# Folded keys of layer 3 as three rounded 32-bit products of high and low parts

## What was changed

From the third pair of batches on (`PARTED_FROM = 2`), each product M_h^T ctx^T of layer 3 is made as three float32r products added up in PSUM: low of M times high of the keys, high times low, high times high. To that end ScalarE rounds `ctxT` and the two halves of `M` to float32r in steps -1, 0 and 1 of the layer (three copies of 96 x 1024), VectorE subtracts them from the sources to make the low parts in steps 0, 1 and 2, and TensorE waits for the third before the first parted product. The parts lie in buffers of the feed-forward parts. Two semaphores are renamed and used by both.

```diff
--- before.py
+++ after.py
@@ -71,6 +71,8 @@
 FIRST, LAST = -5, 36
 NORM_STEPS = TILES + 5
 DRAIN = range(TILES - 2, TILES + 3)
+PARTED_FROM = 2
+HIGH_AT, LOW_AT = {-1: (0,), 0: (1,), 1: (2,)}, {0: (0,), 1: (1,), 2: (2,)}
 OPENING = (-5, -4, -3)
 OPENING_EXPERT = {1: {4: -5, 5: -4, 6: -3}, 2: {4: -5, 6: -4, 8: -3}}
 FOLD_EXPERT = {0: 0, 2: 1, 4: 2, 6: 3}
@@ -244,8 +246,8 @@
         self.half_added = sem("half_added")
         self.sparse_added = sem("sparse_added")
         self.rowsT_done = sem("rowsT_done")
-        self.rows_high = sem("rows_high")
-        self.rows_low = sem("rows_low")
+        self.high_made = sem("high_made")
+        self.low_made = sem("low_made")
         self.weights_copied = sem("weights_copied")
         self.slot_gu = sem("slot_gu")
         self.slot_silu = sem("slot_silu")
@@ -541,6 +543,10 @@
         stored = [s.out_stored0, s.out_stored1]
         xs_high, xs_low = (v[:, 0, :].rearrange("p (a t) -> p a t", a=2) for v in (xh, xl))
         slot_w = sb("slot_w", [P, 2, 4, P], F32R)
+        M_high, M_low = (w[:, 0:16 * D].rearrange("p (h d) -> p h d", d=D) for w in (w_high, w_low))
+        keys_high, keys_low = (v.rearrange("p a t -> p (a t)") for v in (xh, xl))
+        parts3 = [(keys_high[0:DC, :], keys_low[0:DC, :], ctxT[0:DC, :])] + [
+            tuple(v[0:DC, 8 * k:8 * k + 8, :].rearrange("p h d -> p (h d)") for v in (M_high, M_low, M)) for k in range(2)]
         ffn_tiles = {1: 8, 2: 10}
         k0 = {1: 0, 2: len(DENSE[1])}
         k_end = len(DENSE[1]) + len(DENSE[2])
@@ -1103,6 +1109,12 @@
                     filled(a.halves - 1)
                     if routed:
                         route_exponential(a.l, t)
+                    if a.l == 3 and t in HIGH_AT:
+                        for n in HIGH_AT[t]:
+                            high, _, src = parts3[n]
+                            act.wait_ge(s.gu_done, k_end)
+                            act.wait_ge(s.m_evac, a.mn0 + 2)
+                            act.activation(high, src, ACT.Copy).then_inc(s.high_made, 1)
                     if a.l == 3 and t == TILES:
                         rounded_weights()
                         act.preload_act_table(ACT.Silu)
@@ -1167,7 +1179,7 @@
                     J = SLOTS * (l - 1) + j
                     act.wait_ge(s.rowsT_done, J + 1)
                     done(act, s.slot_gu, J - 2)
-                    act.activation(xs_high[:, j % 2, :], turn_bank(j), ACT.Copy).then_inc(s.rows_high, 1)
+                    act.activation(xs_high[:, j % 2, :], turn_bank(j), ACT.Copy).then_inc(s.high_made, 1)
 
                 last_route_exponential(l)
                 for d in part(l, False):
@@ -1408,6 +1420,11 @@
                         between()
                     if a.l == 0:
                         first_norm()
+                    if a.l == 3 and t in LOW_AT:
+                        for n in LOW_AT[t]:
+                            high, low, src = parts3[n]
+                            dve.wait_ge(s.high_made, 2 * SLOTS + n + 1)
+                            dve.tensor_tensor(low, src, high.bitcast(F32), ALU.subtract).then_inc(s.low_made, 1)
 
                 return step
 
@@ -1898,8 +1915,8 @@
 
                 def low(j):
                     J = SLOTS * (l - 1) + j
-                    dve.wait_ge(s.rows_high, J + 1)
-                    dve.tensor_tensor(xs_low[:, j % 2, :], turn_bank(j), xs_high[:, j % 2, :].bitcast(F32), ALU.subtract).then_inc(s.rows_low, 1)
+                    dve.wait_ge(s.high_made, J + 1)
+                    dve.tensor_tensor(xs_low[:, j % 2, :], turn_bank(j), xs_high[:, j % 2, :].bitcast(F32), ALU.subtract).then_inc(s.low_made, 1)
 
                 def slot_product(j):
                     J = SLOTS * (l - 1) + j
@@ -2285,6 +2302,17 @@
                                     pe.wait_ge(s.ctxT_evac, 2)
                             else:
                                 done(pe, s.g_evac, a.gfill0 + 2 * a.halves * pair + kk - 1)
+                            if a.l == 3 and pair >= PARTED_FROM:
+                                if pair == PARTED_FROM and kk == 0:
+                                    pe.wait_ge(s.low_made, 2 * SLOTS + 3)
+                                at = slice(group_at(3, pair) * P, group_at(3, pair) * P + P)
+                                for h in range(4):
+                                    out, n = GV[:, P * h:P * h + P], 4 * kk + h
+                                    mm(out, M_low[0:K, n, :], keys_high[0:K, at], stop=False)
+                                    mm(out, M_high[0:K, n, :], keys_low[0:K, at], start=False, stop=False)
+                                    ins = mm(out, M_high[0:K, n, :], keys_high[0:K, at], start=False)
+                                ins.then_inc(s.g_done, 1)
+                                return
                             for h in range(4):
                                 ins = mm(GV[:, P * h:P * h + P], M[0:K, 4 * kk + h, :], ctxT[0:K, ds(group_at(a.l, pair) * P, P)])
                             ins.then_inc(s.g_done, 1)
@@ -2494,14 +2522,14 @@
                 def turn_rows(j):
                     J = slots0 + j
                     pe.wait_ge(s.rows_loaded[J % X_RING], 16 * (J // X_RING + 1))
-                    done(pe, s.rows_low, J - 2)
+                    done(pe, s.low_made, J - 2)
                     for q in range(2):
                         ins = pe.transpose(turn_bank(j)[:, P * q:P * q + P], xs[:, J % X_RING, q, 0:D], ident[:, :])
                     ins.then_inc(s.rowsT_done, 1)
 
                 def slot_gate_up(j):
                     J = slots0 + j
-                    pe.wait_ge(s.rows_low, J + 1)
+                    pe.wait_ge(s.low_made, J + 1)
                     pe.wait_ge(s.weights_copied, 2 * J + 2)
                     if j >= 4:
                         pe.wait_ge(s.slot_hid, J - 3)
```

## What the kernel has to compute

```python
xn = layernorm(x) * ln_gamma + ln_beta
q = xn @ Wq;  k, v = split(context @ Wkv)          # context: ctx_768 (16, 64, 96)
dots = einsum('bhnd,bhmd->bhnm', q, k) * scale
dots = where(mask, dots, -inf)
out = einsum('bhnm,bhmd->bhnd', softmax(dots), v)
x = x + tanh(g_xattn[3]) * (out @ Wo + bo)
```

## Where the time went without the edit

| | before |
|---|---|
| median of 3 runs | 1142.93 us (1142.15 to 1143.61) |
| profiled execution, its own time | 1146.26 us |
| its span | 1144.5 us |
| TensorE busy (matmul) | 1048.6 us, 92% |
| TensorE weight load | 760.3 us, 66% |
| VectorE busy | 885.4 us, 77% |
| ScalarE busy | 593.1 us, 52% |
| GpSimd busy | 628.8 us, 55% |
| mean granted TensorE clock | 0.954 |

### One profiled run, no edit

The page is one execution under the profiler, slowest core; times in us unless marked ns, Lnnn a source line. Parts: engine busy times, 40 slices in busy tenths (PEclk is TensorE's granted clock), DMA queues, the critical chain, the costliest instruction groups (busy, mean ns, idle before and its releaser), DMA issues. The chain is left out here.

```text
span 1144.5 us, 23633 instructions
## 1 busy us (share of the span) xinstructions
PE 1048.6 (92%) x7372; PEld 760.3 (66%) x7372; DVE 885.4 (77%) x2332; ACT 593.1 (52%) x1234; POOL 628.8 (55%) x942
## 2 busy tenths in 40 slices
PE   7999977999998899999999998999999999999754
PEld 5666565566666679957777776678985767766623
DVE  3888856899998668677778887666766888878597
ACT  3555532666554235455555553234526666766476
POOL 2445545543255655278767767862406777787310
PEclk8999988899998799999999999999999999999985
DMA  8997020000000026500000000114600000000002
GB/s 218 389 400 305 1 84 1 1 2 2 2 28 25 31 72 162 153 17 22 22 20 19 24 22 25 33 39 109 160 10 19 20 21 22 19 16 1 1 0 74
DMA packets 71555, 74.16 MB, mean 65 GB/s; under 512 B 9866, under 2 KB 57492, under 8 KB 71316
## 3 DMA queue, kind: packets, MB, share of 16 engines
q1 hardware_dynamic: 65300, 60.13, 16.5%
q0 software_dynamic: 6144, 12.64, 3.8%
HBM read 26.97 MB, written 45.78 MB: 64 GB/s over the span
## 5 line engine op out<-in xcount | busy, mean ns | idle before, releaser
L1312 DVE TENSOR_REDUCE nmax<-S 128x16 f32<-128x1024 f32 (+1 forms) x128 | 139.3, 1088 | 77.9 <-PE S L2064 50.5
L813 POOL TENSOR_TENSOR arena<-arena,zinv 128x1024 f32<-128x1024 f32 (+1 forms) x96 | 154.9, 1614 | 63.3 <-DVE zinv L1406 62.7
L2064 PEld LDWEIGHTS OX<-arena,pT 128*128 128x128 f32 x1280 | 150.8, 192 | 45.5 <-issue 44.8
L2064 PE MATMUL OX<-arena,pT 128*128 128x128 f32 x1280 | 165.5, 281 | 5.2 <-ACT pT L1010 5.2
L1010 ACT ACTIVATE pT<-PT 128x512 f32<-128x512 f32 x224 | 123.7, 596 | 59.0 <-PE PT L2165 58.3
L1372 DVE TENSOR_TENSOR arena<-S,nmax 128x1024 f32<-128x1024 f32 (+1 forms) x128 | 135.9, 1062 | 0.3 <-PE PT L2165 0.3
L2165 PE MATMUL PT<-ident,arena 128*128 128x128 f32 x896 | 125.4, 281 | 8.6 <-POOL arena L813 8.3
L2165 PEld LDWEIGHTS PT<-ident,arena 128*128 128x128 f32 x896 | 102.7, 144 | 40.8 <-POOL arena L813 30.9
L1024 ACT ACTIVATE arena<-arena 128x1024 f32<-128x1024 f32 (+1 forms) x128 | 120.9, 945 | 16.1 <-DVE arena L1372 15.0
L756 POOL TENSOR_TENSOR inverse<-moments,eps 128x2 f32<-128x2 f32 (+1 forms) x111 | 21.8, 197 | 189.6 <-DVE moments L1367 136.3
L764 POOL TENSOR_TENSOR inverse<-inverse,neg_half 128x2 f32<-128x2 f32 (+1 forms) x148 | 99.0, 669 | 11.8 <-POOL inverse L756 0.2
(11 more groups left out here) (392 smaller groups left out, 2422.9 us busy)
## 6 DMA issues: line engine op xcount, KB each, us to landing
x_sorted<-q_in SPq DMA_DIRECT2D x37, 387.0 KB, 5.1
y_sorted<-q_in SPq DMA_DIRECT2D x37, 384.0 KB, 4.8
arena<-x_sorted SPq DMA_DIRECT2D x62, 129.0 KB, 2.5
y_sorted<-arena SPq DMA_DIRECT2D x62, 128.0 KB, 2.1
x<-in_x SPq DMA_DIRECT2D x4, 512.0 KB, 7.2
out<-x SPq DMA_DIRECT2D x8, 256.0 KB, 2.3
moe_flat<-y_sorted,pos POOLq DMA_INDIRECT x96, 2.6
moe_flat<-in_L_gate_up_T SPq DMA_DIRECT2D x1, 1280.0 KB, 7.9
```

The lines of the kernel that those rows point to most:

```text
L813: pool.tensor_tensor(pr, pr, z, ALU.mult).then_inc(s.probs_done, 1)
L1312: dve.tensor_reduce(nmax[:, p, 0:H], S[p][:, 0:W].rearrange("p (h k) -> p h k", h=H), AX.X, ALU.max, negate=True).then_inc(s.max_done, 1)
L2064: return pe.matmul(out, lhsT, rhs, start=start, stop=stop)
```

## Timing with the edit

The kernel now needs 0.72% more time.

| | before | after |
|---|---|---|
| median of 5 runs | 1142.93 us (1141.06 to 1143.65) | 1152.67 us (1148.13 to 1154.85) |
| ratio to before, 95% interval | | 1.0072 [1.0054, 1.0090] |
| profiled execution, its own time | 1146.26 us | 1148.13 us |
| its span | 1144.5 us | 1146.4 us |
| TensorE busy (matmul) | 1048.6 us | 1050.2 us |

The changed kernel is slower, by 9.7 us in the medians and by 0.54 to 0.90% in the ratio. The two profiled spans hide most of that: the run profiled before took 1146.26 us, more than any of the five in the table, while the run profiled after is the fastest of its five, and it was ahead before layer 3 began. The read of the first sorted rows of layer 1 was issued at 421.8 us in the profile before and at 417.2 us in the one after, with a granted clock of 0.74 against 0.87 in the 40 us from 360 on, where nothing was changed.

A forecast was written before the change was run, and what follows sets the result against it. TensorE was taken to bound the middle of layer 3. 96 heads at 0.117 us more (11.2 us) plus 1 us of setup made 12 us in all, so 1155 us, range 1148 to 1190 us.

The forecast's parts named there:

- The bound: Middle of layer 3: TensorE busy 40.00 of 40.00 us at full clock, so work added there lengthens the step by as much.
- The cost of a product: Folded keys, layer 3: weight load holds each rounded product at about 0.12 us, 0.36 us a head, 0.117 us more.
- The float32 product: Folded keys of layer 3 before the change: one plain float32 product a head, 0.243 us, from four taking 906.16 to 907.13.
- Nothing is hidden in a full TensorE.: Layer 3, six pairs of batches with 16 heads: the added time of all 96 heads counts in full, 11.2 us.
- The setup: Three rounding copies on ScalarE, three subtractions on VectorE, about 1.2 us each, over four tile steps: 1 us charged.
- The sum: Whole kernel: 11.2 us for 96 heads and 1 us of setup, in all 12 us, giving 1155 us; slower 0.87.
- The opposite risk: Folded keys: narrow rounded products stream at plain float32 rate, 0.243 us each, 0.73 a head, 1190 us; no separate chance.
- The way to a faster kernel: Folded keys: load hides better, product needs half of 0.12 us, head 0.18 us, 6 us back, 1138 us; faster 0.08.

## Afterwards

### Why the prediction was right, and where it was off

**The bound.** It was said that TensorE is full in the middle of layer 3 and that what is added there is paid for. That held: TensorE was busy for 40.00 of 40.00 us before and after, and the period of two tile steps went from 13.21 to 14.05 us at full granted clock.

**The cost of a product, the main cause.** It was said that the weight load of 128 columns, and not the halved streaming, holds a rounded product at about 0.12 us, so that three take 0.36 us against 0.243 us for a plain float32 product. Measured are 0.11 us for a product and 0.33 to 0.35 us for a head. The 0.12 us was the spacing of products with 256 columns; the estimate from the durations of the loads, 0.11 us for 128 columns, was the better one. This is the cause of the slower time: one weight load of 128 columns more for each of 96 heads, 96 x 0.11 = 10.6 us, on an engine that is full. With the low part of M left out, two products a head, the kernel was back at the old time (1.0009 [0.9991, 1.0027]). With two of the three products cut to 64 streamed columns it stayed slow (1.0078 [1.0061, 1.0095]); with two of the three loads cut to 64 columns and all columns streamed, it came down to 1.0019 [1.0004, 1.0035], at 0.06 us for each of the short loads.

The Trainium skill, "TensorE: Matmul & The Clock Gate", section "LDWEIGHTS (loading the stationary operand)", gives the time of a load as its columns divided by 1.2 in nanoseconds, whatever the number of rows: an estimate of 107 ns for 128 columns and 53 ns for 64. The traces agree, with 0.11 and 0.06 us from start to start; the records of the loads themselves last longer, 191 to 192 and 136 to 138 ns, and overlap. Its section "Back-to-back issue gap" gives about 81 ns for sustained products of 128 columns; here, with 4-byte weights, it was 0.11 us, and the measurement decides.

**The float32 product.** It was said to take 0.243 us, by the 0.97 us of one fill (four heads) that follows transposes and has a gap of some 0.08 us at its start. The other fill of the same step takes 0.89 us (904.39 to 905.28 us), 0.22 us a head, two records of 0.11 us. Both sides of the difference were thus a little too large, and the difference (0.117 us forecast, 0.11 us of one record measured) came out nearly right; that the two errors cancel is luck.

**"Nothing is hidden in a full TensorE."** This step missed by a little. The twelve odd tile steps with three products a head add 12 x 0.84 = 10.1 us, but the updates of x, one at the end of each tile, spread over 8.5 us more (208.9 against 200.4 us). In the kernel before TensorE lost 1.5 us from 980 to 1020 us to probabilities that GpSimd delivered late; in the changed one it lost none there. A stretch of 40 us was taken for the whole stage.

**The setup.** 1 us was charged for three roundings and three subtractions. They last 1.04 and 1.16 us each, near the 1.2 us estimated, but with them alone the kernel took 1.0006 [0.9994, 1.0018] times the time before: nothing that can be told from zero. Of the charge a profile shows 0.48 us, one wait of TensorE for ScalarE behind the first rounding.

**The sum.** 12 us were forecast, 9.7 us measured in the medians: the product a little cheaper, the idle time of 1.5 us filled, the setup about free. The profiles account for 8.5 us of it, which the interval of the ratio (6.2 to 10.3 us) covers; the rest can't be told from the spread of the runs. The opposite risk, that narrow rounded products stream at the rate of plain float32 (1190 us), was priced too high: it took the 0.243 us of a whole plain product, two records, for one rounded product, which is one record. At the rate of a plain record, 0.43 us for 512 columns, 128 columns need 0.11 us too, so the time of the changed kernel alone couldn't tell that risk from the forecast. It was the run with two short loads, 0.06 us for 128 streamed columns, that ruled it out. The way to a faster kernel, loads that hide so well that a product needs 0.06 us, exists only with half as many columns to load.

### What to carry to other kernels

Count weight loads before columns. Where a rounded product streams no more columns than it loads, each one costs its load, here 0.11 us for 128 columns of 4-byte weights, and splitting one plain float32 product of two records into three rounded ones costs half as much again; by these traces rounding pays when one load serves many streamed columns: in the kernel before, rounded products of 512 columns start 0.23 us apart (852.21, 852.45, 852.67 us), three take some 0.70 us, and a plain float32 product of 512 columns takes 0.86 us (two in the 1.72 us from 902.56 to 904.28 us). That comparison is an estimate from two places of one trace; no run made the exchange. And a price per record holds upwards, not downwards: one load more cost 9.7 us, while one load fewer gave back only 4.3 us, since the next chain (here scores, the softmax on VectorE and GpSimd) stood close behind: with one rounded product a head the period of two tile steps fell from 13.21 to 12.66 us, not to the 12.3 us that two fills of 0.44 us less would give.

### What was not expected of the hardware

- A plain float32 product of 128 columns and two rounded ones cost TensorE the same, 0.22 us, although the rounded ones need no more than 0.06 us each to stream. Both have two loads of 128 columns. For the rounded ones the load sets the pace; for the plain one no run parts load and stream, as its two records would need 0.11 us each for streaming alone by the 0.43 us of a 512-column record.
- The two rounded products of a head that share the same weights, one behind the other, are given two full loads, 192 ns in the profile and 0.11 us apart; nothing is saved by their standing together.
- With loads of 64 columns, products that stream 128 columns start 0.06 us apart. Loads can be made cheaper by narrowing them, at the price of output rows.
